# One block with a written order per engine for the last five units, the recurrence and the expert mixture

## The edit

The two blocks become one. The pipeline runs up to the step in which unit 47 is scored (50 steps of the former 56), and what is left of units 43 to 47 follows in an order written out for each engine, with the earlier half's normalisation, projections and recurrence placed between. The hidden values of the feed-forward then go to another pair of PSUM banks. Inverse deviations of the three wide normalisations come from one power on GpSimd instead of a Newton chain on VectorE. In the mixture, GpSimd sums three pairs of experts, and the combining matmul runs five times into one bank. The tail's large tiles become views of tiles of the local layers.

```diff
-def local_layers(nc, const, weights, tail, made):
+def local_layers_and_tail(nc, const, weights, tail, out, made, tail_made):
...
+        STEPS = TOTAL + 2
...
+            def wide_inverse_deviations(ln, n):
+                pool.wait_ge(eps_ready, START + n - LN_EARLIER + 1)
+                own_wait(pool, tail_passed)
+                nc.gpsimd.tensor_tensor(ln.rstd[:, :], ln.var[:, :], exponents[:, :], ALU.pow).then_inc(ln.rstd_ready, 1)
...
+            def mixture():
+                for n in range(PAIRED):
+                    pool.wait_ge(yg_ready, START + 2 * n + 2)
+                    nc.gpsimd.tensor_tensor(pairs[n], ys[2 * n], ys[2 * n + 1], ALU.add).then_inc(pair_ready, 1)
...
+            def ln_wide_mean(src, wide):
+                nc.tensor.matmul(wide, mean_w[:, :], src, start=True, stop=True).then_inc(earlier_ln.mean_ready, 1)
+
+            def project_wkv(which, c):
+                nc.tensor.matmul(proj_bank[which, c], tail.w[:, which, :], wh[:, half(c)], start=True, stop=True).then_inc(proj_ps, 1)
+
+            def drain():
+                u43, u44, u45, u46, u47 = (Unit(n) for n in range(TOTAL - 5, TOTAL))
+                ln_mean(u44)
+                after(pe, h_ready, u43.n)
+                hidden(u43, projected)
+                scores(u47, 0)
+                scores(u47, 1)
+                ln_var(u44)
+                after(pe, hidden_ready, u43.n, NFB, NFB)
+                ffn_out(u43, None)
+                after(pe, normal_ready, u46.n)
+                after(pe, oT_ready, u45.n)
+                probs_across(u46, None)
+                ln_spread(u44)
+                after(pe, xn_ready, u44.n)
+                out_projection(u45, u46)
+                after(pe, h_ready, u44.n)
+                hidden(u44, projected)
+                weighted(u46)
+                ln_mean(u45)
+                after(pe, exp_ready, u47.n, 2, 2)
+                pe.wait_ge(x_ready, START + UPS // 2)
+                ln_wide_mean(x[:, 0:CH], earlier_wide)
+                ln_var(u45)
+                after(pe, normal_ready, u47.n)
+                after(pe, oT_ready, u46.n)
+                probs_across(u47, None)
+                ln_spread(u45)
+                after(pe, xn_ready, u45.n)
+                out_projection(u46, u47)
+                weighted(u47)
+                ln_mean(u46)
+                earlier_ln.tensor_var(pe, LN_EARLIER, earlier_small)
+                after(pe, hidden_ready, u44.n, NFB, NFB)
+                after(pe, xa_done, u43.n, 1, UNITS + 1)
+                ffn_out(u44, None)
+                ln_var(u46)
+                after(pe, h_ready, u45.n)
+                hidden(u45, projected)
+                ln_spread(u46)
+                earlier_ln.tensor_spread(pe, LN_EARLIER, earlier_wide)
+                after(pe, oT_ready, u47.n)
+                after(pe, xn_ready, u46.n)
+                out_projection(u47, None)
+                pe.wait_ge(earlier_ln.out_ready, START + LN_EARLIER + 1)
+                pe.wait_ge(wkv_loaded, START + 48)
+                project_wkv(KEY, EARLIER)
+                ln_mean(u47)
+                after(pe, hidden_ready, u45.n, NFB, NFB)
+                after(pe, xa_done, u44.n, 1, UNITS + 1)
+                ffn_out(u45, None)
+                after(pe, h_ready, u46.n)
+                hidden(u46, projected)
+                ln_var(u47)
+                project_wkv(VALUE, EARLIER)
+                ln_spread(u47)
+                after(pe, hidden_ready, u46.n, NFB, NFB)
+                after(pe, xa_done, u45.n, 1, UNITS + 1)
+                ffn_out(u46, None)
+                after(pe, h_ready, u47.n)
+                hidden(u47, projected)
+                after(pe, hidden_ready, u47.n, NFB, NFB)
+                after(pe, xa_done, u46.n, 1, UNITS + 1)
+                ffn_out(u47, None)
+
...
+                def expert(e):
+                    if e >= 2:
+                        pe.wait_ge(y_ready, START + e - 1)
+                    nc.tensor.matmul(expert_bank[e % 2], expert_w[:, e, :], hm, start=True, stop=True).then_inc(expert_ps, 1)
+
+                def spread_gate(e):
+                    if e >= 2:
+                        pe.wait_ge(yg_ready, START + e - 1)
+                    nc.tensor.matmul(gate_bank[e % 2], expert_spread[:, e, :], gate_partsT[:, :], start=True, stop=True).then_inc(gate_spread_ps, 1)
+
+                def combine(n):
+
+                    if n < PAIRED:
+                        pe.wait_ge(pair_ready, START + n + 1)
+                    else:
+                        pe.wait_ge(yg_ready, START + PAIRED + n + 1)
+                    term = pairs[n] if n < PAIRED else ys[PAIRED + n]
+                    ins = nc.tensor.matmul(mixed_wide, combine_w[:, :], term, start=n == 0, stop=n == PAIRED + 1)
+                    if n == PAIRED + 1:
+                        ins.then_inc(c_ps, 1)
+
+                for e in range(4):
+                    expert(e)
+                pe.wait_ge(setup, START + 1)
+                pe.wait_ge(parts_ready, START + 1)
+                for c in range(BLOCKS):
+                    ins = nc.tensor.matmul(norm_bank[0:WIN, c * P:(c + 1) * P], gate_parts[:, c, :], ident16[:, :], start=True, stop=True)
+                ins.then_inc(parts_ps, 1)
+                expert(4)
+                pe.wait_ge(partsT_ready, START + 1)
+                spread_gate(0)
+                spread_gate(1)
+                expert(5)
+                spread_gate(2)
+                spread_gate(3)
+                expert(6)
+                spread_gate(4)
+                combine(0)
+                expert(7)
+                spread_gate(5)
+                spread_gate(6)
+                combine(1)
+                spread_gate(7)
+                combine(2)
+                combine(3)
+                combine(4)
+
+            drain()
+            recurrence()
+            mixture()
...
+            def drain():
+                u43, u44, u45, u46, u47 = (Unit(n) for n in range(TOTAL - 5, TOTAL))
+                gelus(u43, projected)
+                ln_squares(u44)
+                nc.scalar.preload_act_table_set("exp_and_others")
+                exponentials(0, (0, PAIRS), u47)
+                h_out(u44)
+                probs_out(u46)
+                exponentials(1, (0, PAIRS), u47)
+                ln_squares(u45)
+                outputs_out(u46)
+                act.wait_ge(wkv_loaded, START + 48)
+                nc.scalar.activation(ew[:, :], decay[:, 0:1], ACT.Exp).then_inc(decay_ready, 1)
+                nc.scalar.preload_act_table_set("gelu_and_others")
+                earlier_ln.scalar_squares(act, LN_EARLIER)
+                probs_out(u47)
+                h_out(u45)
+                gelus(u44, projected)
+                outputs_out(u47)
+                ln_squares(u46)
+                gelus(u45, projected)
+                h_out(u46)
+                earlier_ln.scalar_out(act, LN_EARLIER, [(slice(0, P), wh[:, half(EARLIER)])], modcol(const, 1, 0, 0))
+                project_out(KEY, EARLIER)
+                ln_squares(u47)
+                gelus(u46, projected)
+                project_out(VALUE, EARLIER)
+                h_out(u47)
+                gelus(u47, projected)
...
+            def mixture():
...
+                for e in range(4):
+                    silu(e)
+                act.wait_ge(parts_ps, START + 1)
+                nc.scalar.activation(gate_partsT[:, :], norm_bank[0:WIN, :], ACT.Copy).then_inc(partsT_ready, 1)
+                for e in range(4, EXPERTS):
+                    silu(e)
+
...
+            def eps_added(ln, n, ps):
+                dve.wait_ge(ln.var_ready, START + n + 1)
+                nc.vector.tensor_scalar(ln.var[:, :], ps, EPS, None, ALU.add).then_inc(eps_ready, 1)
...
+            def drain():
+                u43, u44, u45, u46, u47 = (Unit(n) for n in range(TOTAL - 5, TOTAL))
+                centre(u44)
+                gated(u43, projected)
+                maxima(0, u47)
+                ln_var(u44)
+                maxima(1, u47)
+                ln_normed(u44)
+                residual_ffn(u43)
+                result(u43)
+                residual(u45)
+                centre(u45)
+                reciprocals(u47)
+                normalise(u47)
+                ln_var(u45)
+                earlier_ln.vector_centre(dve, LN_EARLIER, x[:, 0:CH], earlier_wide)
+                ln_normed(u45)
+                residual(u46)
+                gated(u44, projected)
+                centre(u46)
+                eps_added(earlier_ln, LN_EARLIER, earlier_small)
+                residual_ffn(u44)
+                ln_var(u46)
+                result(u44)
+                ln_normed(u46)
+                normed(earlier_ln, LN_EARLIER, earlier_wide, modcol(const, 1, 1, 0))
+                gated(u45, projected)
+                dve.wait_ge(decay_ready, START + 1)
+                nc.vector.tensor_scalar(wdec[:, :], ew[:, :], -1.0, None, ALU.mult)
```

(80 more changed lines are left out.)

462 lines of the change are left out of this document (200 added, 262 removed).

## What the kernel has to compute

```python
        for i in range(DEPTH):
            x = attn_layer(shift_tokens(x), Wqkv[i], q_scale[i], k_scale[i], Wo[i]) + x
            x = ffn_layer(shift_tokens(x), ln_g[i], ln_b[i], W1[i], b1[i], W2[i], b2[i]) + x
        return x
...
            def step(carry, kv):
                aa, bb, pp = carry
                kt, vt = kv
                ww = u + kt
                p = jnp.maximum(pp, ww)
                e1 = jnp.exp(pp - p)
                e2 = jnp.exp(ww - p)
                y = (e1 * aa + e2 * vt) / (e1 * bb + e2)
                ww2 = pp + w
                p2 = jnp.maximum(ww2, kt)
                e1 = jnp.exp(ww2 - p2)
                e2 = jnp.exp(kt - p2)
                return ((e1 * aa + e2 * vt, e1 * bb + e2, p2), y)
...
            rwkv = jax.nn.sigmoid(r) * wkv
            out = jnp.einsum('btc,dc->btd', rwkv, W_out)
...
        logits = jnp.einsum('bsh,eh->bse', tokens, gate_w)
        probs = jax.nn.softmax(logits, axis=-1)
        top2_w, top2_idx = jax.lax.top_k(probs, 2)
...
        expert_out = jax.nn.silu(jnp.einsum('nh,edh->ned', flat, expert_w) + expert_b[None, :, :])
        gathered = jnp.take_along_axis(expert_out, flat_idx[:, :, None], axis=1)
        mixed = jnp.sum(gathered * flat_w[:, :, None], axis=1)
        out = jnp.einsum('bsh,dh->bsd', mixed.reshape(B, S, H), combine_w)
...
    h = _layernorm(x, axis=-1) * (1 + ca) + sa
    x = x + ga * _L1_attn_ref(h, L1_attn_W_rvk, L1_attn_W_out, L1_attn_time_decay, L1_attn_time_first)
    h = _layernorm(x, axis=-1) * (1 + cb) + sb
    x = x + gb * _L1_ffn_ref(h, L1_ffn_gate_w, L1_ffn_expert_w, L1_ffn_expert_b, L1_ffn_combine_w)
```

## Where the time went without the edit

| | us |
|---|---|
| time, median of 3 runs | 1072.8 (1059.06, 1072.8 and 1075.47) |
| time of the profiled execution | 1059.76 |
| its span on the slowest core (core 0) | 1058.0 |
| spans of the 8 cores | 1051.1 to 1058.0 |
| TensorE busy | 969.5 (92%) |
| VectorE busy | 799.3 (76%) |
| ScalarE busy | 802.8 (76%) |
| GpSimd busy | 354.4 (34%) |

### Profiler output for the unedited kernel

How to read it: one execution, slowest core, us unless ns; L and a number is a source line. 1 busy time by engine, 2 the same in 40 slices (tenths; PEclk the granted TensorE clock), 3 DMA queues, 4 the chain that set the end, 5 groups by cost and what they waited for, 6 DMA issues and landing times. The chain is left out here.

```text
span 1058.0 us, 45206 instructions; the slowest of 8 cores (1051.1 to 1058.0 us)
## 1 busy us (share of the span) xinstructions
PE 969.5 (92%) x18960; PEld 787.8 (74%) x18960; DVE 799.3 (76%) x2020; ACT 802.8 (76%) x2344; POOL 354.4 (34%) x415
## 2 busy tenths in 40 slices
PE   6986799999999999999999999999999999968547
PEld 4675678888888888888888888787878787757221
DVE  2776878888888887878787878787888888744653
ACT  2762769888888888888888888888888888874412
POOL 0003444343433434343434343434252524200033
PEclk9898999999999999999999999999999999997655
DMA  8303554545453645463646454635453535300000
GB/s 250 108 2 87 116 120 82 119 103 125 94 119 85 132 108 112 90 136 88 134 90 135 92 114 111 133 91 111 94 110 76 108 77 105 80 22 1 0 1 10
DMA packets 37644, 99.72 MB, mean 94 GB/s; under 512 B 9888, under 2 KB 11040, under 8 KB 37312
## 3 DMA queue, kind: packets, MB, share of 16 engines
q0 software_dynamic: 15360, 50.34, 26.1%
q1 hardware_dynamic: 22080, 46.49, 16.0%
HBM read 21.04 MB, written 0.26 MB: 20 GB/s over the span
## 5 line engine op out<-in xcount | busy, mean ns | idle before, releaser
L1155 ACT ACTIVATE loc_probs<-loc_scored,loc_ebias,loc_rnorm 128x64 f32<-128x64 f32 x768 | 301.1, 416 | 3.2 <-DVE loc_ebias L1325 3.2
L892 PE MATMUL loc_projected<-loc_hs,loc_wqk 128*128 128x128 f32 x1536 | 194.3, 280 | 3.7 <-DVE loc_mask_rows L1250 1.8
L892 PEld LDWEIGHTS loc_projected<-loc_hs,loc_wqk 128*128 128x128 f32 x1536 | 180.7, 193 | 8.5 <-issue 6.4
L853 POOL COPY loc_key_wide<-loc_rnorm 128x1024 f32<-128x1024 f32 x48 | 49.8, 1038 | 393.4 <-DVE loc_rnorm L1302 393.4
L1155 ACT ACTIVATION_READ_ACCUMULATOR loc_probs<-loc_scored,loc_ebias,loc_rnorm 128x1 f32 x768 | 167.2, 218 | 0.0
L1272 DVE SCALAR_TENSOR_TENSOR loc_msin<-loc_projected,loc_params,loc_tab 128x512 f32<-128x512 f32 x192 | 142.4, 742 | 0.0
L1136 ACT ACTIVATE loc_sq<-loc_projected 128x512 f32<-128x512 f32 x192 | 112.0, 623 | 39.8 <-DVE loc_msin L1272 39.8
L1315 DVE TENSOR_TENSOR loc_kr<-loc_ks,loc_scored 128x1024 f32<-128x1024 f32 x48 | 58.6, 1221 | 66.5 <-PE loc_scored L921 66.5
L992 PE MATMUL loc_line_bank<-loc_oT,loc_wo 128*128 128x128 f32 x768 | 100.9, 286 | 4.9 <-DVE xa L1391 4.8
L956 PE MATMUL loc_mixed<-loc_wv,loc_hs 128*64 128x512 f32 x384 | 93.0, 605 | 11.8 <-ACT loc_oT L1181 11.7
L992 PEld LDWEIGHTS loc_line_bank<-loc_oT,loc_wo 128*128 128x128 f32 x768 | 92.0, 196 | 8.7 <-issue 3.7
(11 more groups left out here) (265 smaller groups left out, 1884.9 us busy)
## 6 DMA issues: line engine op xcount, KB each, us to landing
loc_ks<-loc_msin POOLq DMA_DIRECT2D x96, 256.0 KB, 4.1
loc_qr<-loc_msin POOLq DMA_DIRECT2D x96, 256.0 KB
loc_veven<-loc_vodd SPq DMA_DIRECT2D x192, 64.0 KB
loc_veven<-loc_vodd SPq DMA_DIRECT2D x96, 128.0 KB
loc_wqk<-wqk_dram SPq DMA_DIRECT2D x12, 512.0 KB, 4.4
loc_wv<-wv_dram SPq DMA_DIRECT2D x6, 512.0 KB, 4.0
loc_wo<-wo_dram SPq DMA_DIRECT2D x6, 512.0 KB, 4.2
loc_tab<-tables_dram SPq DMA_DIRECT2D x1, 2048.0 KB, 10.2
```

Of the source, the lines that this page charges most:

```text
L892: ins = nc.tensor.matmul(projected[:, half, (p % 4) * UNIT:(p % 4 + 1) * UNIT], wqk[u.layer % 2][:, 1 - i, p * P:(p + 1) * P], hs[u.n % 3] ...
L1155: ins = nc.scalar.activation(probs[u.odd][:, p, hp, :], scored[:, hp, p * 2 * WIN:(p + 1) * 2 * WIN], ACT.Exp, bias=ebias[u.odd][:, k:k + ...
```

## Expected

The prediction took chains of dependent work, with no engine full, to bound the last five steps and the two layers behind. Its terms, 15 + 4 + 2 - 1 = 20 us, took 1059 us to 1039 us, range 1026 to 1052.

## Measured

Faster: a run takes 2.7% less time than it did.

| | before | after |
|---|---|---|
| time, median of 4 runs | 1072.3 us (1059.06 to 1075.47) | 1035.46 us (1035.18 to 1036.05) |
| time of the profiled execution | 1059.76 us | 1035.43 us |
| span of the slowest core (core 0 in both) | 1058.0 us | 1033.5 us |

The change makes the kernel faster: the ratio of times is 0.9725, 95% interval 0.9672 to 0.9778. In some executions, whatever the kernel, a part of the cores shows a lower clock than the others and the time is longer, which spreads the times of before, so the two profiled executions (24.3 us apart), each with spans within 7 us of one another, are the pair to compare.

What follows compares the result with a forecast made beforehand.

Steps and rivals of the forecast that it cites:

- 15 us in the drain: Last five pipeline steps: the written order cuts 53.8 us to about 38 us, 15 us saved.
- 4 + 2 in the tail: After the pipeline: 4 us from moving the earlier half's recurrence, 2 us from two Newton chains becoming powers.
- 1 us lost in the mixture: Expert mixture: extra combining matmuls cost about 6 us, an earlier clock rise returns most; net 1 us lost.
- 7 us of waits to a bare chain of 31 us: Last unit's chain in the drain: estimated 31 us bare, about 38 us with waits of in-order engines.
- seven of ten table loads go: ScalarE in the last five steps: the written order keeps three of ten table loads, five being 1.28 us from one line.
- The two powers: Tail normalisations: each 2.05 us Newton chain becomes a power of about 0.55 us plus handover; two give 2 us.
- four more combining matmuls at half clock for 6 us: Mixture: one combining matmul becomes five, four more of about 2.0 us; about 6 us at 2.00 us per expert.
- an earlier rise of the clock: Mixture: TensorE works unbroken sooner, so its clock rises sooner and gives most of the 6 us back.
- the clock rises after unbroken work: Mixture: the last expert's 1.75 us, against 2.00 us, was put down to TensorE's clock rising after unbroken work.
- The strongest case against: Drain keeps 54 us through in-order queues, five combining matmuls stay at low clock, +6 us: 1065 us.

## Review

### Why the prediction was right, and which term was mis-sized

The prediction said 1039 us, by 15 us in the drain, 4 + 2 in the tail, and 1 us lost in the mixture. The kernel took 1035.5 us, faster by 24.3 us between the two profiled executions.

**The drain: 15 us forecast, 14.3 measured (mean of 8 cores; 15.2 on the slowest).** This is the main cause of the outcome: the last five units and the earlier half's work run in an order written out per engine. The stretch from TensorE's spread of the scaling factors of the last unit's keys to the own half's normalisation fell from 54.08 to 39.79 us. It needs both halves of that order. With the same lists, but the earlier half's work placed behind the last unit, the units' own path from that spread to the last update of x was as short (40.38 us, against 39.74 in the new kernel and 53.76 in the old), yet the own half's normalisation began 53.36 us after the spread, and the kernel was only 1.1% faster than before. Behind the units that work costs 13.6 us, and 2.3 more in the next stage; in the gaps it costs about 1.0 us, as two cores without it, at full clock, had a path of 38.72 us.

How near the 15 came is in part luck: the prediction added 7 us of waits to a bare chain of 31 us and showed no row for them. Its remark that seven of ten table loads go was true and carried nothing: with six of them left out of the old kernel, the time was 1.0007 of before.

The prediction named no clock in the drain, and the clock carries a part. Before, TensorE fell to half clock in stretches of the drain on every core, and an output projection took 3.65 us instead of 2.05; in the new kernel all eight cores keep the full clock to the drain's end, within 0.6 us. Unread matmuls that kept the old drain's clock up shortened it by 2.4 us, and by 3.2 on a core where it was up nearly throughout. The path there was 50.5 us, so at full clock in both the old order and the new one with filled gaps are 10.8 us apart: of the path's 14.0 us, at least 3.2 are the clock and at most 10.8 the order, as the unread matmuls may cost something themselves. The work in the gaps goes with the clock too: without it six of eight cores fell to half clock within the path and took 40.1 to 43.5 us. Lists for TensorE alone, TensorE and VectorE, and all three large engines, put into the old steps, lengthened the drain by 2.5, 1.3 and 1.6 us.

**The tail: 6 us forecast, 4.2 measured (3.3 + 0.9).** The two powers, which replace chains of Newton steps, were taken at 0.55 us, the price of one 128x1 operation; these are 128x4 and took 1.02 and 1.05 us. From the matmuls of the variances to those that spread the result, each normalisation is shorter by 0.8 to 0.9 us on core 0 (4.24 to 3.38 and 4.15 to 3.34), not 1. What else was won lies in the own half's first normalisation (12.3 to 8.8 us on core 0), where a projection, a copy, a scan and three short operations of the earlier half's recurrence stood in the chain before. This is read from the chains; no run took the powers and the recurrence apart. The recurrence itself still takes 18.0 us: its chain moved from GpSimd to VectorE, where a scan of 2.10 us and a reciprocal of 3.36 us stand in it.

**The mixture: 1 us lost forecast, 5.1 gained (6.9 on the slowest core). This is the mis-sized term, and its sign came out the other way.** The prediction took four more combining matmuls at half clock for 6 us and let an earlier rise of the clock give most of that back, without adding up how much. The rise was right in kind and taken too small; the price was no price. Before, the clock came up 13 to 20 us after the gate's logits (on one core for 3.4 us also after 5), so that most of the mixture ran at half clock. In the new kernel it is full about 5 to 7 us after them on every core; the experts then take 1.05 us each instead of 2.00, and the three last combining matmuls 2.86 us together. With two experts ahead of the gate's transposes instead of four, and the other order that this brings behind them, the mixture took 24.72 us and all but 0.2 us of the gain was gone: 22.5 us on cores where the clock rose early and fell back once, 25.6 to 27.1 where it rose late. An estimate from those cores: each microsecond at half clock cost 0.4 us, and 15 of them in the mean against 6 in the new kernel make 3.6 us of the loss, which leaves 1.3 for the order.

The wording of the prediction, that the clock rises after unbroken work, is too simple. Before, TensorE worked unbroken for about 12.5 us, from 1035.47 us to the rise at 1048 on core 0; in the new kernel for some 6.6 us, from the logits at 1010.11 to the rise. With two experts ahead of the gate's transposes, TensorE on core 6 was busy through all 8 us from 1020 to 1028 us and stayed at 0.50. The Trainium skill says on the page "TensorE: Matmul & The Clock Gate", section "Part 1: The HAM clock gate": "the default state is throttled, and activity releases the throttle." This case's traces agree that the full clock came behind work; those 8 busy us at 0.50 show that a busy engine alone did not bring it at once.

The five combining matmuls were not a price either. With one running sum on GpSimd and one combining matmul, the mixture and what follows took 3.6 us longer: six additions of about 1.4 us each ran back to back for 8.30 us, TensorE waited 5.42 us for them and took the matmul behind them at half clock (2.08 us).

The strongest case against, that the drain keeps its 54 us because the in-order queues wait on each other, didn't happen to this kernel, but it did to the three in which lists were rewritten within the old steps (55.3 to 56.6 us). The drain fell short by 0.7 us and the tail by 1.8, the mixture gave 6.1 more: together about the 3.5 us by which the forecast was too slow. So the total is nearer than its terms, because two misses of one sign took off from one of the other.

### What to carry to other kernels

Where a pipeline runs empty, follow the last unit's own chain, write every engine's list for it, and put independent work into the waits that are left; a list for one engine moves the wait to the next. Price the matmuls of such a stretch at both clock levels, and look for the order that gives TensorE work early: here four experts' matmuls ahead of a wait instead of two, with the order behind them, were worth 4.9 us. A cost seen on an engine that would have waited anyway (here six table loads) is no saving until a run shows it.

### What was not expected of the hardware

- In the mixture with two experts ahead, cores of one chip with the same program first got the full clock 5 to 6 us, 13 us, or 17 to 21 us after the logits, which moved the stage by up to 4.6 us from core to core. With four ahead it rose about 5 to 7 us after them on all of them.
- The recurrence's last scan on VectorE took 2.10 us where the others of its size took 1.22 to 1.30, and the GpSimd product beside it 2.00 us where others took 1.26 to 1.52. Before, the same pair took 2.22 and 2.13. The scan ahead of it overlapped that product by 0.9 us too and took 1.27, so that the two engines hold each other up is likely, but no run tested it.
- A reciprocal of 128x512 on VectorE took 3.36 us, five times a product of that size (0.66 to 0.70 us).
